# Where a decoder's context keys and values are made: one stage of their own, or the first feed-forward

## The diff under test

The function that made all four layers' keys and values becomes a class whose methods give each engine its part for a given list of layers. The block after the first self-attention now calls it for the first layer only. For layers two to four the same parts stand in the first feed-forward's block: the projections between the masked transposes and the experts' matmuls, the folds behind the output product, ScalarE's copy of the value rows before the first Gelu and its copies of the folds behind the last one, GpSimd's part before its one power, VectorE's part before it waits for the output product. The operations and their sizes are the same; the copy of value rows, one operation before, is one for each of the two calls.

```diff
+        later = Context(core, CROSS[1:], packs, pack_sems, packs["context"], pack_sems["context"], ctx,
+                        (0, 1), (4, 5, 6), (0, 1))
 
         with nc.Block() as block:
             @block.tensor
...
                 pe.wait_ge(mT_ready.handle, mT_ready.at(E * BATCH))
                 pe.wait_ge(oT_ready.handle, oT_ready.at(BATCH))
+                later.tensor_rows(pe)
                 pe.wait_ge(b1_sem, 16)
...
                     last.then_inc(y_ps.handle, 1)
+                later.tensor_folds(pe)
 
             @block.gpsimd
             def _(pool):
                 norm_gpsimd(core, pool)
+                later.gpsimd(pool)
                 pool.wait_ge(var_eps.handle, var_eps.at(1))
...
+                later.scalar_rows(act)
                 for n in range(C * BATCH):
                     c, b = divmod(n, BATCH)
                     act.wait_ge(h_ps.handle, h_ps.at(n + 1))
                     act.activation(hT[:, c, b * SEQ:(b + 1) * SEQ], core.bank[4 + n % 4], ACT.Gelu)\
                        .then_inc(h_ready.handle, 1)
+                later.scalar_folds(act)
...
                 link(dve.tensor_tensor(y[:, :, :], core.xn[:, :, :], spread(w[:, L0F["bo"]], 1, TILES), ALU.add))
+                later.vector(dve, link)
                 for b in range(BATCH):
                     dve.wait_ge(y_ps.handle, y_ps.at(b + 1))
...
     attend(0)
-    prepare_context(core, CROSS, w, w_sem, w["context"], w_sem["context"])
+    first_context(core, w, w_sem)
     attend_context(0)
```

More of the change, by code:

```diff
@@ L1112, in __init__ @@
             at += width
[L1115 to L1136, removed]
-    with ExitStack() as ctx:
[L1139 to L1170, removed]
@@ new lines, with __init__, sbuf, heads_on_diagonal @@
+class Context:
+    def __init__(self, core, cfgs, w, w_sem, ctx_w, ctx_sem, ctx, row_banks, banks, score_banks):
+        self.core, self.cfgs, self.w, self.w_sem, self.ctx_sem = core, cfgs, w, w_sem, ctx_sem
+        self.banks, self.score_banks = dict(zip([cfg.name for cfg in cfgs], banks)), score_banks
+        sig = core.sig
+        self.k_done, self.v_done, self.v_copied = sig("cx_k"), sig("cx_v"), sig("cx_v_copied")
+        self.k_made, self.v_made, self.folded, self.copied = (sig("cx_k_made"), sig("cx_v_made"), sig("cx_folded"),
+                                                              sig("cx_copied"))
+        self.v_biased = sig("pool_chain")
+        self.ctxT = ctx_w[:, 0:BATCH * KEYS]
+        self.wk, self.wv, self.rows, at, chunk = {}, {}, {}, BATCH * KEYS, 0
+        for cfg in CROSS:
+            self.wk[cfg.name] = ctx_w[:, at:at + cfg.inner]
+            self.wv[cfg.name] = ctx_w[:, at + cfg.inner:at + 2 * cfg.inner]
+            at += 2 * cfg.inner
+            if cfg in cfgs:
+                self.rows[cfg.name] = slice(chunk, chunk + cfg.chunks)
+                chunk += cfg.chunks
+        self.chunks = chunk
+        self.k_ps, self.v_ps = [core.bank[n].rearrange("p (c s) -> p c s", s=BATCH * KEYS) for n in row_banks]
+        self.from_x = [cfg for cfg in cfgs if cfg.from_x]
+        def sbuf(name, shape):
+            return ctx.enter_context(core.nc.sbuf_tensor(f"cx_{cfgs[0].name}_{name}", shape, F32))
+        self.k_rows, self.v_rows = [sbuf(name, [P, chunk, BATCH * KEYS]) for name in ("k_rows", "v_rows")]
+        self.k_heads = {cfg.name: sbuf(f"{cfg.name}_k", [P, cfg.chunks, BATCH, cfg.per_chunk]) for cfg in self.from_x}
+        self.v_heads = {cfg.name: sbuf(f"{cfg.name}_v", [P, cfg.chunks, BATCH, cfg.per_chunk]) for cfg in cfgs}
+    def heads_on_diagonal(self, engine, cfg, to, rows):
+        mask = self.core.const[f"head_mask{cfg.dh}"][:, 0:cfg.heads_per_chunk]
+        src = rows[:, self.rows[cfg.name], :].rearrange("p c (b k) -> p (c b) k", k=KEYS)
+        hc = cfg.heads_per_chunk
+        return engine.tensor_tensor(to.rearrange("p c b (h k) -> p (c b) h k", h=hc), spread(src, 2, hc),
+                                    spread(spread(mask, 1, cfg.chunks * BATCH), 3, KEYS), ALU.mult)
+    def value_block(self, cfg, b, c):
+        at, core = self.banks[cfg.name], self.core
+        bank = core.bank[at] if cfg.prob_chunks < 4 else core.bank[at + b]
+        first = 0 if cfg.prob_chunks == 4 else b * cfg.prob_chunks * D
+        heads = self.v_heads[cfg.name]
+        if cfg.chunks == 1:
+            return [(bank[:, first + k * D:first + (k + 1) * D], heads[:, 0, b, k * P:(k + 1) * P], {})
+                    for k in range(cfg.prob_chunks)]
+        per_block = P // cfg.per_chunk
+        k, row = c // per_block, c % per_block * cfg.per_chunk
+        return [(bank[row:row + cfg.per_chunk, first + k * D:first + (k + 1) * D], heads[:, c, b, :],
+                 dict(tile_position=(0, row)))]
+    def tensor_rows(self, pe):
+        pe.wait_ge(self.ctx_sem, 16)
+        for ps, weights, done in ((self.k_ps, self.wk, self.k_done), (self.v_ps, self.wv, self.v_done)):
+            for cfg in self.cfgs:
+                for c in range(cfg.chunks):
+                    last = pe.matmul(ps[:, self.rows[cfg.name].start + c, :],
+                                     weights[cfg.name][:, c * P:(c + 1) * P], self.ctxT, start=True, stop=True)
+            last.then_inc(done.handle, 1)
+    def tensor_folds(self, pe):
+        for n, cfg in enumerate(self.cfgs):
+            pe.wait_ge(self.w_sem[cfg.name], 16)
+            pe.wait_ge(self.v_made.handle, self.v_made.at(n + 1))
+            for b in range(BATCH):
+                for c in range(cfg.chunks):
+                    for out, lhsT, tile in self.value_block(cfg, b, c):
+                        last = pe.matmul(out, lhsT, self.w[cfg.name][:, cfg.cols["wo"]][:, c * D:(c + 1) * D],
+                                         start=True, stop=True, **tile)
+            last.then_inc(self.folded.handle, 1)
+        for n, cfg in enumerate(self.from_x):
+            pe.wait_ge(self.k_made.handle, self.k_made.at(n + 1))
+            for b in range(BATCH):
+                for c in range(cfg.chunks):
+                    at = b * cfg.heads * KEYS + c * cfg.per_chunk
+                    last = pe.matmul(self.core.bank[self.score_banks[n]][:, at:at + cfg.per_chunk],
+                                     self.w[cfg.name][:, cfg.cols["wq"]][:, c * D:(c + 1) * D],
+                                     self.k_heads[cfg.name][:, c, b, :], start=True, stop=True)
+            last.then_inc(self.folded.handle, 1)
+    def scalar_rows(self, act):
+        act.wait_ge(self.v_done.handle, self.v_done.at(1))
+        act.copy(self.v_rows[:, :, :], self.v_ps[:, 0:self.chunks, :]).then_inc(self.v_copied.handle, 1)
+    def scalar_folds(self, act):
+        core = self.core
+        for n, cfg in enumerate(self.cfgs):
+            act.wait_ge(self.folded.handle, self.folded.at(n + 1))
+            to, at = core.value_w[cfg.name][:, :, :, :].rearrange("p b k d -> p (b k d)"), self.banks[cfg.name]
+            if cfg.prob_chunks == 4:
+                act.copy(to.rearrange("p (a s) -> p a s", a=2), core.psum[:, at:at + 2, :])\
+                   .then_inc(self.copied.handle, 1)
+            else:
+                act.copy(to, core.bank[at][:, 0:BATCH * cfg.prob_chunks * D]).then_inc(self.copied.handle, 1)
+        for n, cfg in enumerate(self.from_x):
+            act.wait_ge(self.folded.handle, self.folded.at(len(self.cfgs) + n + 1))
+            act.copy(core.score_w[cfg.name][:, :, :].rearrange("p b s -> p (b s)"),
+                     core.bank[self.score_banks[n]][:, 0:BATCH * cfg.heads * KEYS]).then_inc(self.copied.handle, 1)
+    def gpsimd(self, pool):
+        link = Chain(pool, self.v_biased)
+        pool.wait_ge(self.core.consts_loaded, 16)
+        pool.wait_ge(self.v_copied.handle, self.v_copied.at(1))
+        for cfg in self.cfgs:
+            if cfg.biased:
+                rows = self.v_rows[:, self.rows[cfg.name], :]
+                bias = self.w[cfg.name][:, cfg.cols["bv"]]
+                pool.wait_ge(self.w_sem[cfg.name], 16)
+                link(pool.tensor_tensor(rows, rows, spread(bias, 2, BATCH * KEYS), ALU.add))
+            self.heads_on_diagonal(pool, cfg, self.v_heads[cfg.name][:, :, :, :], self.v_rows).then_inc(self.v_made.handle, 1)
+        self.pool_links = link.count
+    def vector(self, dve, link):
+        dve.wait_ge(self.core.consts_loaded, 16)
+        dve.wait_ge(self.k_done.handle, self.k_done.at(1))
+        for cfg in self.cfgs:
+            pack, cols = self.w[cfg.name], cfg.cols
+            rows, ps = self.k_rows[:, self.rows[cfg.name], :], self.k_ps[:, self.rows[cfg.name], :]
+            if cfg.biased:
+                dve.wait_ge(self.w_sem[cfg.name], 16)
+                link.begin(dve.tensor_scalar(rows, ps, pack[:, cols["bk"]], cfg.scale, ALU.add, ALU.mult))
+            else:
+                link.begin(dve.tensor_scalar(rows, ps, cfg.scale, None, ALU.mult))
+        link.finish()
+        for cfg in self.from_x:
```

(50 more changed lines are left out.)

## What the kernel has to compute

```python
    x = x + _L0_attn_ref(_layernorm(x, axis=-1), L0_attn_Wq, ...)
    x = x + _L0_xattn_ref(_layernorm(x, axis=-1), ctx_768, L0_xattn_Wq, L0_xattn_bq, L0_xattn_Wk, ...)
    x = x + _L0_ffn_ref(_layernorm(x, axis=-1), L0_ffn_W_router, L0_ffn_W1, L0_ffn_b1, L0_ffn_Wo, ...)
```

```python
        q = (x @ Wq).reshape(B, S, HEADS, DIM_HEAD).transpose(0, 2, 1, 3)
        k = (context @ Wk).reshape(B, L, HEADS, DIM_HEAD).transpose(0, 2, 1, 3)
        v = (context @ Wv).reshape(B, L, HEADS, DIM_HEAD).transpose(0, 2, 1, 3)
        attn = jnp.einsum('bhsd,bhld->bhsl', q, k) * scale
        attn = jax.nn.softmax(attn, axis=-1)
        out = jnp.einsum('bhsl,bhld->bhsd', attn, v)
        out = out.transpose(0, 2, 1, 3).reshape(B, S, INNER)
        return out @ Wo + bo
```

## Where the time went without the edit

| | |
|---|---|
| time, median of 3 runs | 1008.86 us (1004.7 to 1009.34) |
| the profiled execution: its own time, its span | 1009.46 us, 1007.7 us |
| mean granted TensorE clock | 0.861 of full speed |
| TensorE busy | 769.3 us (76%) |
| VectorE busy | 578.3 us (57%) |
| ScalarE busy | 444.8 us (44%) |
| GpSimd busy | 368.0 us (37%) |

### Profiler output for the unedited kernel

How to read it: one execution, slowest core, us unless ns; L and a number is a source line. 1 busy time by engine, 2 the same in 40 slices (tenths; PEclk the granted TensorE clock), 3 DMA queues, 4 the chain that set the end, 5 groups by cost and what they waited for, 6 DMA issues and landing times. The chain is left out here.

```text
span 1007.7 us, 14790 instructions
## 1 busy us (share of the span) xinstructions
PE 769.3 (76%) x5228; PEld 463.0 (46%) x5228; DVE 578.3 (57%) x1424; ACT 444.8 (44%) x671; POOL 368.0 (37%) x742
## 2 busy tenths in 40 slices
PE   4799777799568878999988888765779977457760
PEld 2545364644332245667762222352444544347660
DVE  6978336510584167211158988378688837637772
ACT  3277613231147733322232877524237743137751
POOL 5467336200355531000042232120347633278572
PEclk9699978899788998999995999975769999757885
DMA  8330000000014001111001300000014000437632
GB/s 292 108 98 31 2 1 0 1 1 0 1 32 127 32 1 43 32 43 42 10 17 48 108 19 1 1 1 1 17 48 121 7 2 0 137 81 153 186 100 78
DMA packets 33630, 50.83 MB, mean 50 GB/s; under 512 B 4181, under 2 KB 22869, under 8 KB 33305
## 3 DMA queue, kind: packets, MB, share of 16 engines
q1 hardware_dynamic: 31576, 45.87, 14.8%
q0 software_dynamic: 1984, 4.07, 2.1%
HBM read 37.41 MB, written 12.52 MB: 50 GB/s over the span
## 5 line engine op out<-in xcount | busy, mean ns | idle before, releaser
L744 ACT ACTIVATE l_attn_probs<-psum 128x1024 f32<-128x1024 f32 (+3 forms) x256 | 189.9, 789 | 66.7 <-PE psum L685 66.0
L845 DVE TENSOR_REDUCE l_attn_maxes<-psum 128x1 f32<-128x512 f32 (+2 forms) x320 | 183.4, 630 | 36.6 <-PE psum L665 22.6
L702 PE MATMUL psum<-l_attn_probs,l_attn_v_now 128*32 128x512 f32 (+3 forms) x1024 | 110.4, 504 | 12.1 <-POOL l_attn_probs L566 9.0
L661 PE MATMUL psum<-heads_kT,heads_qT 64*128 64x512 bf16 (+3 forms) x384 | 103.5, 357 | 20.3 <-DVE l_attn_maxes L845 14.6
L138 POOL TENSOR_TENSOR rstd<-var_eps,minus_half 128x4 f32<-128x4 f32 x24 | 24.7, 1027 | 248.6 <-DVE var_eps L124 248.6
L566 POOL TENSOR_SCALAR_AFFINE_SELECT l_attn_probs<-l_attn_probs 128x256 f32<-128x256 f32 x192 | 79.9, 424 | 80.6 <-ACT l_attn_probs L744 78.3
L145 PE MATMUL psum<-constants 128*128 128x256 f32 x184 | 60.6, 496 | 32.5 <-PEq L1560 11.6
L685 PE MATMUL psum<-l_attn_q2T,heads_kT 64*128 64x512 bf16 (+3 forms) x384 | 68.8, 345 | 8.5 <-ACT l_attn_q2T L798 4.2
L163 ACT COPY x_normed_T<-psum 128x512 f32<-128x512 f32 x24 | 13.7, 587 | 117.8 <-PE psum L153 117.7
L145 PEld LDWEIGHTS psum<-constants 128*128 128x128 f32 x184 | 45.6, 257 | 43.3 <-issue 34.4
L1757 ACT ACTIVATE l_ffn_hT<-psum 128x1024 f32<-128x1024 f32 x32 | 32.7, 1023 | 67.8 <-PE psum L1735 67.8
(11 more groups left out here) (341 smaller groups left out, 1462.9 us busy)
## 6 DMA issues: line engine op xcount, KB each, us to landing
l_ffn_w_up<-in_l_up SPq DMA_DIRECT2D x31, 256.0 KB
l_attn_stacks<-l_attn_split SPq DMA_DIRECT2D x24, 192.0 KB, 2.9
heads_qT<-l_attn_stacks SPq DMA_DIRECT2D x24, 192.0 KB
heads_kT<-l_attn_stacks SPq DMA_DIRECT2D x24, 192.0 KB
l_ffn_w<-in_l_w SPq DMA_DIRECT2D x16, 256.0 KB, 3.0
l_ffn_w_down<-in_l_down SPq DMA_DIRECT2D x31, 129.0 KB, 2.9
l_attn_stacks<-l_attn_split SPq DMA_DIRECT2D x24, 128.0 KB, 2.6
constants<-in_consts SPq DMA_DIRECT2D x1, 1686.0 KB, 6.7
```

The costliest lines, as they stand in the source:

```text
L661: last = pe.matmul(out, heads_of(qT, g, h // 2, half)[:, qt * P:(qt + 1) * P], heads_of(kT, g, h // 2, half)[:, 0:width], start=True, stop ...
L702: last = pe.matmul(core.bank[6][32 * h:32 * h + 32, q_from:SEQ], v_now[g % 2][:, kt, h, :], probs[(g * TPB + kt) % 3][:, h, q_from:SEQ], s ...
L744: act.activation(probs[(g * TPB + kt) % 3][:, 2 * pair:2 * pair + 2, q_from:SEQ], core.psum[:, b0:b0 + 2, 0:SEQ - q_from], ACT.Square if S ...
L845: dve.tensor_reduce(maxes[g % 2][:, qt, heads[0]:heads[-1] + 1:2], ring_bank(item)[:, 0:len(heads) * width].rearrange("p (h w) -> p h w", ...
```

## Measured

New time over old: 0.9956, so close to no change.

The changed kernel took 1003.71 us (median of 20 runs, 999.59 to 1006.14) beside 1008.79 us for the kernel before (20 runs, 1003.57 to 1011.13): a ratio of 0.9956, 95% interval 0.9942 to 0.9971, about 4.4 us or 0.44% faster by the ratio (the two medians lie 5.1 us apart). Compared once more on a chip (12 and 24 runs), it took 1001.94 us beside 1006.11 us, ratio 0.9966 (0.9946 to 0.9985). The profiled execution of the changed kernel has a span of 1001.2 us, against 1007.7 us.

What follows compares the result with a forecast made beforehand. The context stage was taken as a 19.1 us chain of steps waiting on each other. Terms -9.6 + 2.8 + 1.3 - 0.8 = -6.3 us took 1008.86 us to about 1002.5 us, range 998.5 to 1006.5 us.

Steps and rivals of the forecast that it cites:

- the context stage gives back 9.6 us: Stage making keys and values, nearly every step waiting for the one before: 19.1 us falls to about 9.5 us.
- the first feed-forward pays 2.8 us for the projections: Between masked transposes and experts' matmuls on TensorE: 24 added records, priced at 3.31 us for 28, all paid.
- a cold warm-up costs the first cross-attention 1.3 us: After little TensorE work, the first cross-attention's warm-up may take 5.19 us; 1.3 of the 2.4 us is counted.
- a warmer TensorE saves 0.8 us at the second layer's norm: Folds leave TensorE warmer, so the warm-up after the feed-forward can shrink from 5.19 us; about 0.8 us reaches the end.
- the band within half a per cent: Whole kernel: outcome within 0.5% of the time before, chance 0.32, beside 0.62 for faster and 0.06 for slower.
- the folds, the spreading and the copies are hidden: First feed-forward: folds fit TensorE's 11.56 us idle behind VectorE's normalisation; copies, bias and spreading fall on mostly idle engines.
- the 8.7 us of the forecast: Folds after TensorE's last product in the feed-forward: 56 records at 8.03 us for 52, inside 11.56 us idle.
- that the projections cost their own duration and no more: First feed-forward, before the experts' matmuls: the projections add 2.8 us, with no further cost counted there.
- What lies behind the feed-forward: Stages after the first feed-forward: the sum holds no term for them beyond the 0.8 us saved at the next warm-up.

## Review

### Why the prediction was right, and what it missed

The forecast was 1002.5 us, 6.3 us less than before: the context stage gives back 9.6 us, the first feed-forward pays 2.8 us for the projections, a cold warm-up costs the first cross-attention 1.3 us, and a warmer TensorE saves 0.8 us at the second layer's norm. Measured: 1003.71 us beside 1008.79 us, about 4.4 us by the ratio 0.9956 (0.9942 to 0.9971). It lay in the range and in the direction foretold. The gain was a third smaller than forecast by the ratio and a fifth smaller by the medians, and at 0.44% it falls in the band within half a per cent, to which the forecast gave 0.32; the interval reaches both sides of that bound.

**The main cause of the gain.** The context stage is a chain in which nothing overlaps, so with three of four layers taken out it became 9.44 us long where it had been 19.11 us: 9.67 us less, against 9.6 us forecast. In a second pair of traces it was 9.17 and 19.38 us.

**The main cost.** The 24 projection records stand on TensorE's path. With the clock up they delay the experts' matmuls by 2.73 us, against 2.8 us forecast. With the later layers' context work left out altogether the stretch from the norm to the experts was 2.70 us shorter than in the changed kernel's first trace (18.50 against 21.20 us), and everything behind it in the feed-forward was equal within 0.1 us, so the folds, the spreading and the copies are hidden, as foretold. The folds took 5.8 us (245.86 to 251.62 us) and not the 8.7 us of the forecast, which had priced them at the pace of the context stage, whose first folds ran at a clock of 0.50. With the projections put in place of the feed-forward's warm-up the kernel took 999.87 us against 1001.94 us for the changed kernel beside it; the intervals of the two overlap, but the trace shows the experts starting right behind the transposes again (0.72 us).

**A step that failed: that the projections cost their own duration and no more.** The granted clock falls at moments that differ from execution to execution, and in one of three traces with this feed-forward it fell under the inserted records. In one pair of traces that ran alike up to that point, the changed kernel dropped from 1.00 to 0.50 under the projections and the experts' first eight records took 6.35 us instead of 3.70 us; the feed-forward was 6.05 us longer than before there, and 2.25 us longer in the other pair. A third pair comes from the two kernels with extra matmuls in the context stage, whose feed-forwards are those of the changed kernel and of the kernel before: 77.59 and 75.74 us. Over the three pairs the feed-forward got 3.4 us longer on average. The Trainium skill, "TensorE: Matmul & The Clock Gate", section "What's actually happening", says that the gate has two states and that its observation runs freely and does not restart with the kernel, so that the moment of the change varies. The traces agree: only the 0.50 and 1.00 levels last, and the same program's first feed-forward took 76.09 us in one execution and 73.69 us in another.

**The warm-up at the first cross-attention (+1.3 us) and at the second layer's norm (-0.8 us).** Neither came. In the changed kernel's first trace the first warm-up did take 4.80 us in place of 2.83 us. The transposes behind it, which waited for VectorE before, then ran without a wait, so the next matmul started 6.00 us into the stage and not 5.10 us, and the whole cross-attention was only 0.16 us longer (43.43 us against 43.27 us). In its second trace the warm-up ran at full clock, 2.83 us. At the second layer's norm the warm-up took 5.35 us against 5.19 us. TensorE idled 5.88 us in front of it, not 11.56 us, and the clock was at 0.50 when it began all the same; the folds shortened the idle time and ended it no later.

**What lies behind the feed-forward.** This is the larger step that failed: apart from the 0.8 us at the second layer's norm, the forecast put a change in those stages at nothing, and gave no reason. This table adds up two traces of each kernel (us):

| stretch | before | changed | difference of the means |
|---|---|---|---|
| context stage | 19.11, 19.38 | 9.44, 9.17 | -9.9 |
| first cross-attention | 43.27, 41.16 | 43.43, 41.17 | +0.1 |
| first feed-forward | 76.09, 73.69 | 78.34, 79.74 | +4.2 |
| second layer's norm to the last feed-forward's norm | 597.05, 597.20 | 599.48, 598.63 | +1.9 |
| the last feed-forward's norm to the end | 145.4, 141.4 | 144.2, 142.5 | 0.0 |
| span | 1007.7, 999.9 | 1001.2, 998.2 | -4.1 |

The fourth line holds 1.9 us of loss, in stages whose code did not change. The sum of the lines, -3.7 us, and a start of the context stage 0.3 us earlier make the -4.1 us of the span within rounding. Against the forecast the context stage came out 0.3 us better, the first cross-attention 1.2 us better, the feed-forward 1.4 us worse and the stages behind it 2.7 us worse. That the total stayed near the forecast owes 1.2 us to luck: a cost that was counted and did not come covered part of those that were not counted.

The largest piece of the fourth line is the third layer's self-attention: 137.23 and 138.89 us before, 139.10 and 139.12 us changed. Its warm-up in the changed kernel's first trace, and in the first and the second trace of before:

```profile
505.98 5.46 PE L145 MATMUL psum<-constants 128*128 128x256 f32 x12 [3.24 <-PEq L1804]
```

```profile
512.80 4.33 PE L145 MATMUL psum<-constants 128*128 128x256 f32 x12 [3.24 <-PEq L1770]
```

```profile
507.58 5.46 PE L145 MATMUL psum<-constants 128*128 128x256 f32 x12 [3.24 <-PEq L1770]
```

The same idle time stands before all three. In the first trace of before the clock was back at 1.00 after 3.1 us of the stage, in the other two after 5.7 to 5.8 us. So the kernel before shows the long form too, and this stage alone does not tell the kernels apart.

The whole stretch of the fourth line does. The four traces of kernels that have this change, or have it with the projections moved or with extra matmuls in the context stage, took 598.4 to 599.7 us for it; the two of before, before with extra matmuls in the context stage, and the changed kernel with the later layers' context work left out took 596.2 to 597.2 us. Over it the clock stood at 0.50 for 140.1 to 143.3 us in the first four and for 130.7 to 136.0 us in the others, and TensorE was busy 493.6 to 495.6 us against 492.5 to 492.9 us. If the change made no difference, a split as clean as this would come in one of 35 such sets of eight, and the stretch was chosen after the traces were seen. So a loss of some 2 us that goes with the change, and with more time at half clock, is likely but not proved; why the clock should be lower in kernels whose code is the same there is not shown, and no run tested it. It stays open. So does how much of the 4.2 us in the feed-forward is chance.

### What to carry to other kernels

A stage in which each engine waits for the one before gives back nearly its whole length when work is taken out of it, and the work is free only where the engine that gets it is idle: here the folds were, behind VectorE's tail, and the projections were not, ahead of the experts' matmuls. Small matmuls put in front of a long full-rate stretch can cost more than their own time: in one of three traces here the granted clock fell on them, and the next eight records took 2.65 us more. Where the expected gain is under 1%, take more than one trace of each kernel before a stage's difference is read as the change's: two traces of one and the same program differed here by 7.8 us in span, 4.0 us of it in the last feed-forward alone.

### What the runs showed of the hardware

The first bias add on GpSimd (128x64) took 1.18 us in the changed kernel's context stage and 1.11 us before the change, but 0.29 us for the same shape later in that stage before the change and in the feed-forward. In the changed kernel's context stage it started at 127.31 us beside VectorE's spread, which ended at 128.34 us, and it ended itself at 128.49 us; in the changed kernel with extra matmuls in that stage it started at 127.88 us, VectorE's spread ended at 128.92 us, and it ended at 129.06 us. It looks held up until VectorE is done, which would be 0.9 us of the 9.44 us stage; no run separated the two. The Trainium skill, "SBUF — State Buffer", section "Who interferes with whom", states that a VectorE instruction with two SBUF inputs contends with a GpSimd instruction that reads SBUF. The trace agrees in these two places.

With seven extra matmuls whose result nobody reads, issued over a wait of 3.70 us, the granted clock stayed at 1.00 through the changed kernel's context stage, which fell from 9.44 to 7.71 us. The kernel took 999.85 us against 1001.94 us; the intervals of the two overlap.
